# GpSimd masks the diagonal blocks and normalises x; statistics, weight sums and output-weight loads get new places in the plan

### What is the reference?

```python
x = x + layernorm(attention(layernorm(x), Wq, Wk, Wv, Wo, bo))
x = x + layernorm(ffn(layernorm(x), w1, w2, w3))

def quantize(w):                        # 5632 x 2048 weights
    gamma = mean(abs(w))
    return clip(round(w / (gamma + 1e-8)), -1.0, 1.0)
def ffn(x, w1, w2, w3):
    hidden = sigmoid(x @ quantize(w1).T) * (x @ quantize(w2).T)
    return hidden @ quantize(w3).T
# attention: q, k, v projections, rotary embedding on q and k, causal softmax
# (window for 30 heads, global for 2), then out @ Wo.T + bo
```

### Which lines change?

GpSimd now multiplies the diagonal blocks by the triangle (`mask`) and writes all normalised tiles of x (`norm`); both were VectorE's. All 12 local tiles are measured and normalised ahead of the blocks. In the plan, a tile's norm stands two or three blocks after its `stat` for the first two of a pair and one block after for the last two; the sums stand at blocks 2, 3 and 5 of a pair, nine of them in pair 13 and five in pair 14, and there are 50 instead of 44: six tiles of w2 are summed in the attention instead of beside w1. VectorE's `bn_aggr` waits for the norm that used the same statistics two tiles ago. GpSimd's DMA issues stand at blocks too (LATE), in one queue with its masks and norms, and the next pair's weights also wait for the last turned tile of x. Of the 16 output weights, which take the places of global keys, values and x, four are loaded when the global run before the last has ended, six when the values vg 13 are made, four at the last projection and two at the end of the last global run; before, these were none, four, four and eight. The products take the weights in the order of their loads. The turning of the second norm (`transposes2`) follows two groups of products later, and VectorE copies its result after two more bias sums.

```diff
@@ -104,26 +105,26 @@
     for p in range(NPAIR):
         at = []
         if p == 0:
-            at += [(0, "lnorm", 8), (0, "lstat", 10), (1, "lnorm", 9), (1, "lstat", 11),
-                   (2, "lnorm", 10), (3, "lnorm", 11)]
             at += [(4, "stat", 0), (4, "stat", 1), (6, "norm", 0), (6, "norm", 1),
                    (8, "stat", 2), (8, "stat", 3), (9, "norm", 2), (10, "norm", 3)]
-        else:
-            for i in ((6, 7, 8) if p == 1 else (0, 2, 4) if p < 5 else (0, 2, 4, 5)):
-                if na < NFC:
-                    at.append((i, "abs", na))
-                    na += 1
-        if p < 13:
+        slots = {0: (), 1: (6, 7, 8), 13: (1, 2, 3, 5, 6, 8, 9, 11, 12),
+                 14: (1, 3, 5, 7, 9)}.get(p, (2, 3, 5))
+        for i in slots:
+            at.append((i, "abs", na))
+            na += 1
+        if p == 0:
+            at += [(10, "stat", 4), (11, "stat", 5), (12, "norm", 4), (13, "norm", 5),
+                   (15, "stat", 6), (16, "norm", 6), (16, "stat", 7), (17, "norm", 7)]
+        elif p < 13:
             t = 4 * p + 4
-            c = {0: 4, 1: 2}.get(p, 0)
-            at += [(c + 7, "stat", t), (c + 8, "stat", t + 1), (c + 9, "norm", t),
-                   (c + 10, "norm", t + 1), (c + 11, "stat", t + 2), (c + 12, "norm", t + 2),
-                   (c + 12, "stat", t + 3), (c + 13, "norm", t + 3)]
+            c = 2 if p == 1 else 0
+            at += [(c + 6, "stat", t), (c + 7, "stat", t + 1), (c + 9, "norm", t),
+                   (c + 10, "norm", t + 1), (c + 12, "stat", t + 2), (c + 13, "norm", t + 2),
+                   (c + 14, "stat", t + 3), (c + 15, "norm", t + 3)]
         at.sort(key=lambda u: u[0])
         for i, kind, x in at:
             back.setdefault(base[p] + i, []).append((kind, x))
-    for i in range(na, NFC):
-        back.setdefault(base[14] + 10 + i - na, []).append(("abs", i))
+    assert na == NABS
...
+
+
+def late():
+
+
+    at = {}
+    for p in range(1, 15):
+        for kind, part in (("q", 1), ("k", 2), ("v", 2)):
+            b = DONEAT[kind, p - 1, part] + 1
+            if 2 <= p < 14:
+                b = max(b, NORMAT[4 * p - 1] + 1)
+            at.setdefault(b, []).append((kind, p))
+    for p in range(NBLK - 1):
+        at.setdefault(DONEAT["kg", p, 0] + 2, []).append(("table", p + 1))
+    end13 = [e for p, qc, e in RUNS[:-4] if p == 15][-1]
+    for b, tiles in ((end13 + 2, (8, 9, 10, 12)), (DONEAT["vg", 13, 0] + 1, (0, 1, 2, 3, 13, 14)),
+                     (DONEAT["v", 14, 2] + 1, (4, 5, 6, 7)),
+                     (RUNS[LASTG[1]][2] + 2, (11, 15))):
+        at.setdefault(b, []).extend(("wo", i) for i in tiles)
+    return at
+
+
+LATE = late()
+
+WORDER = [x for b in sorted(LATE) for kind, x in LATE[b] if kind == "wo"]
...
             for tt in range(8):
-                t.wait_ge(*v_ln.at(("xlt", "l", tt)))
+                t.wait_ge(*p_nrm.at(("l", tt)))
                 if tt >= 2:
                     t.wait_ge(*a_tr.at(("l", tt - 2)))
                 for k in range(16):
@@ -550,27 +581,27 @@
                 tc, hs = divmod(g, 4)
...
             t.wait_ge(*v_nrm.at(len(RUNS) - 1))
-            for pc in range(16):
-                if pc % 2 == 0:
-                    t.wait_ge(*l_wo[pc // 2].at("all"))
+            for i, pc in enumerate(WORDER):
+                if i % 2 == 0:
+                    t.wait_ge(*l_wo[i // 2].at("all"))
                 for g in range(6):
...
             for g in range(6, 32):
                 t.wait_ge(*v_wo.at(("add", g - 6)))
-                for pc in range(16):
+                for pc in WORDER:
                     m = wo_product(g, pc)
                 m.then_inc(*t_wo.up(g))
-                if g % 4 == 3:
-                    if g == 7:
+                if g % 4 == 1 and g >= 9:
+                    if g == 9:
                         t.wait_ge(*a_gam.at(0))
-                    transposes2(g // 4 - 1)
+                    transposes2(g // 4 - 2)
...
             t.wait_ge(*v_tr.at(("f", 3, 1)))
-            t.wait_ge(*v_wo.at(("add", 31)))
             for i, (n, th) in enumerate(up_order):
-                if i == 3:
+                if i < 6:
+                    t.wait_ge(*v_wo.at(("add", 26 + (i + 4) % 6)))
+                if i == 1:
+                    transposes2(6)
+                if i == 4:
                     transposes2(7)
                 if i == 4:
                     t.wait_ge(*v_tr.at(("f", 7, 1)))
...
                 v.wait_ge(*EV.last)
+                where, x = key
+                if x >= 2 or where == "g":
+                    v.wait_ge(*p_nrm.at((where, x - 2) if x >= 2 else ("l", x + 10)))
                 v.bn_aggr(SM[:, pp * 16:pp * 16 + 2], bnl(pp)).then_inc(
                     *v_ln.up(("var",) + key))
-
...
-            def mask(s):
-                x = EX3(s.n)[:, :, s.o:s.o + 128]
-                v.wait_ge(*a_exp.at(s.n))
-                v.tensor_tensor(x, x, TRI3, ALU.mult).then_inc(*v_msk.up(s.n))
-
...
-            def local_norm(tt):
-                if tt >= 10:
-                    v.wait_ge(*m_l[tt % 2].at(tt - 2))
-                elif tt >= 2:
-                    v.wait_ge(*t_tr.at(("l", tt - 2)))
-                norm(pstage[tt % 4], tt % 2, XLT[tt % 2], ("l", tt))
-
-            for tt in range(10):
+            for tt in range(12):
                 local_stat(tt)
-                if 1 <= tt <= 8:
-                    local_norm(tt - 1)
                 if tt == 8:
                     rope(BEFORE[1])
-            rope(BEFORE[2])
-            rope(BEFORE[3])
-            v.wait_ge(*l_c.at("all"))
+                if tt == 9:
+                    rope(BEFORE[2])
+                    rope(BEFORE[3])
             for b in range(NITER):
-                if 0 < b <= NBLOCK:
-                    for s in STEPS[2 * b - 2:2 * b]:
-                        if s.masked:
-                            mask(s)
...
             for tc in range(9):
                 if tc < 8:
                     add_bias(tc, 0)
-                if tc >= 2:
-                    xln2_tile(tc - 2)
                 if tc:
                     r1_tile(tc - 1)
                 if tc < 8:
                     add_bias(tc, 1)
                 if tc:
+                    if tc >= 2:
+                        xln2_tile(tc - 2)
                     xn_tile(tc - 1)
                 if tc < 8:
                     add_bias(tc, 2)
...
-            def out_weight(i):
-                g.dma_start(wo_t(i), d_wo.ap()[i, :, :]).then_inc(*l_wo[i // 2].up("all", 16))
-
-            g.wait_ge(*l_p[3].at(3))
-            pair_weight(2, 0)
-            pair_weight(1, 0)
-            g.wait_ge(*l_p[1].at(5))
-            pair_weight(0, 0)
...
+            def norm(src, pp, dst, key):
+                g.wait_ge(*a_ln.at(("rstd",) + key))
+                g.tensor_scalar(dst, src, S4(pp, 0), S4(pp, 3), ALU.subtract,
+                                ALU.mult).then_inc(*p_nrm.up(key))
+
+            def mask(s):
+                x = EX3(s.n)[:, :, s.o:s.o + 128]
+                g.wait_ge(*a_exp.at(s.n))
+                g.tensor_tensor(x, x, TRI3, ALU.mult).then_inc(*p_msk.up(s.n))
+
+            for tt in range(12):
+                if tt >= 10:
+                    g.wait_ge(*m_l[tt % 2].at(tt - 2))
+                elif tt >= 2:
+                    g.wait_ge(*t_tr.at(("l", tt - 2)))
+                norm(pstage[tt % 4], tt % 2, XLT[tt % 2], ("l", tt))
+                if tt == 1:
+                    pair_weight(2, 0)
+                    pair_weight(1, 0)
+                if tt == 3:
+                    pair_weight(0, 0)
+                if tt in (5, 6, 7):
+                    k = tt - 5
+                    g.dma_start((WQG, WKG, WVG)[k], srcs[k].ap()[15, :, :]).then_inc(
+                        *l_wg[k].up(0, 16))
             for dst, src in ((CG, d_cg), (SG, d_sg)):
                 g.dma_start(dst, src.ap()[:, 1024:1536]).then_inc(*l_cg.up(0, 16))
+            for b in range(NITER):
+                if 0 < b <= NBLOCK:
+                    for s in STEPS[2 * b - 2:2 * b]:
+                        if s.masked:
+                            mask(s)
+                for kind, x in BACK.get(b, []):
+                    if kind == "norm":
+                        q = PLACE["stat", x]
+                        g.wait_ge(*(m_g[x % 2].at(x - 2) if x >= 2 else m_l[x].at(x + 10)))
+                        norm(stage[q % 2], x % 2, XLT[x % 2], ("g", x))
+                for kind, x in LATE.get(b, []):
+                    if kind == "table":
+                        g.wait_ge(*v_rope.at(("out", "kg", x - 1, 0)))
+                        c0 = 1024 + x * 512
+                        for dst, src in ((CG, d_cg), (SG, d_sg)):
+                            g.dma_start(dst, src.ap()[:, c0:c0 + 512]).then_inc(
+                                *l_cg.up(x, 16))
+                    elif kind == "wo":
+                        if x < 4:
```

(78 more changed lines are left out.)

### What does the profiler show before the change?

One profiled execution on the slowest core, in us unless ns is written; L12 is line 12 of the kernel. 1 busy time (PEld: TensorE's weight loads), 2 busy tenths in 40 slices (PEclk: granted clock), 3 DMA queues, 4 the chain that ended last, 5 costly groups with the idle time before them and its releaser, 6 DMA issues.

```text
span 2122.1 us, 29126 instructions; the slowest of 8 cores (2110.7 to 2122.1 us)
## 1 busy us (share of the span) xinstructions
PE 1939.6 (91%) x10006; PEld 820.1 (39%) x10006; DVE 1313.2 (62%) x1816; ACT 631.8 (30%) x884; POOL 52.8 (2%) x96
## 2 busy tenths in 40 slices
PE   3885899989989999899789999998999999999998
PEld 2332333333333333333334444443444444444443
DVE  6664766677667676653246566666688885344546
ACT  3332555555545554555523311112000000000000
POOL 1000000000000000000100000000000000000000
PEclk9997999999999999999999999999999999999999
DMA  9769776888888888754754699989899995547816
GB/s 259 165 148 184 201 197 170 192 191 228 196 201 197 209 197 223 204 132 80 149 153 177 218 312 314 316 310 321 309 309 315 330 319 182 169 144 236 275 65 214
DMA packets 242462, 462.28 MB, mean 218 GB/s; under 512 B 166032, under 2 KB 166288, under 8 KB 202256
## 3 DMA queue, kind: packets, MB, share of 16 engines
q1 hardware_dynamic: 231760, 423.19, 65.2%
q0 software_dynamic: 10560, 37.23, 10.3%
HBM read 437.69 MB, written 16.78 MB: 214 GB/s over the span
## 4 chain that ended last, share of the span: by engine, by line
PE 53%; DMA 23%; DVE 14%; issue 4%; SPq 4%; ACT 2%; DVEq 0%; POOL 0%; ACTq 0%; POOLq 0%
PE pT L466 7%; PE pG L466 6%; DMA XA<-w_t 6%; DMA XS<-w_t 5%; PE pSA L598 4%; DVE BNL L640 4%; PE pSB L598 4%; DMA AUX<-x_glob 4%; DMA XS<-x_glob 3%; DVE AS L681 3%; PE pSA L618 3%; PE pSB L618 3%; SPq L1181 3%; PE pAV L504 3%; DMA AB<-wo_t 2%
## 5 line engine op out<-in xcount | busy, mean ns | idle before, releaser
L999 ACT ACTIVATE MID<-pSA,BIA 128x1024 bf16<-128x1024 f32 x212 | 221.9, 1047 | 345.7 <-PE pSA L486 308.0
L466 PE MATMUL pG<-XA,WQS 128*128 128x512 bf16 x1008 | 246.5, 387 | 11.7 <-DMA XA<-XL 6.1
L466 PE MATMUL pT<-XA,WQS 128*128 128x512 bf16 x944 | 236.5, 396 | 8.2 <-DVE MID L672 8.2
L999 ACT ACTIVATE MID<-pSB,BIA 128x1024 bf16<-128x1024 f32 (+1 forms) x212 | 207.2, 977 | 0.0
L681 DVE TENSOR_REDUCE AS<-XA 128x1 f32<-128x2048 f32 x88 | 199.3, 2278 | 0.0
L504 PE MATMUL pAV<-MID 128*64 128x512 bf16 (+1 forms) x600 | 112.2, 372 | 55.7 <-DVE MID L693 40.5
L598 PE MATMUL pSA<-MID,WQS 128*128 128x512 bf16 x736 | 162.6, 379 | 0.5 <-DVE SM L797 0.5
L508 PE MATMUL pDN<-MID,ONB 128*64 128x512 bf16 (+3 forms) x848 | 154.8, 366 | 0.0
L598 PE MATMUL pSB<-MID,WQS 128*128 128x512 bf16 x672 | 150.5, 382 | 0.0
L466 PEld LDWEIGHTS pG<-XA,WQS 128*128 128x128 bf16 x1008 | 93.0, 99 | 148.1 <-issue 53.8
L466 PEld LDWEIGHTS pT<-XA,WQS 128*128 128x128 bf16 x944 | 88.9, 101 | 145.9 <-issue 60.3
(11 more groups left out here) (237 smaller groups left out, 2698.8 us busy)
## 6 DMA issues: line engine op xcount, KB each, us to landing
XA<-w_t SPq DMA_DIRECT2D x151, 1024.0 KB, 10.6
XS<-w_t SPq DMA_DIRECT2D x69, 1024.0 KB, 7.4
AUX<-w_t SPq DMA_DIRECT2D x44, 1024.0 KB, 6.2
XS<-x_glob SPq DMA_DIRECT2D x28, 1024.0 KB, 7.1
AUX<-x_glob SPq DMA_DIRECT2D x28, 1024.0 KB, 6.3
WQS<-wk_t POOLq DMA_DIRECT2D x16, 512.0 KB, 9.4
XA<-x_glob SPq DMA_DIRECT2D x8, 1024.0 KB, 5.4
r<-XA SPq DMA_DIRECT2D x8, 1024.0 KB, 4.4
```

Of the source, the lines that this page charges most:

```text
L466: i = t.matmul(pF[g.index % 2], w[:, dc * 128:(dc + 1) * 128], x, start=(dc == 0), stop=(dc == NDC - 1))
L999: a.activation(EX3(n)[:, :, s.o:512], pS3[n % 2][:, :, s.o:512], AF.Exp, bias=(bg_c if s.p == 15 else bl_c)(s.qc, s.kt), scale=0.125).then ...
```

### What were the times without the change?

| what | value |
|---|---|
| time before, median of 3 | 2132.19 us (2128.92 to 2323.36) |
| the profiled execution's own time | 2123.64 us |
| its span, slowest core | 2122.1 us |
| busy share of TensorE (PE) | 91% |
| busy share of VectorE (DVE) | 62% |
| busy share of ScalarE (ACT) | 30% |
| busy share of GpSimd (POOL) | 2%, 96 instructions |
| chain that ended last | PE 53%, DMA 23%, DVE 14% |

### What happened to the run time?

The kernel now needs 7.0% more time.

The changed kernel took 2280.6 us (median), 1.0697 times the kernel before, with a 95% interval of 1.0644 to 1.075: about 7% slower. Some executions of either kernel ran slower with a lower granted clock in the records of the cores (2498.8 us at 0.85 for the changed kernel); the ratios and all comparisons leave those out.

A forecast was written before the change was run, and what follows sets the result against it. TensorE was taken to bound the attention, but not fully. Gains of 35, 13 and 2 us less 4 us at the start made 46 us: 2132 to 2086, called 2088 us, range 2062 to 2128 us.

The forecast's parts named there:

- I assume that a norm fits in it: In the attention: a norm on GpSimd was assumed to fit in one block of 4.4 us, with no row pricing GpSimd.
- The way to the other side: Attention: norm takes a whole block, masks queue, 4.4 us more in 13 pairs, start 10 us; 2176 us; slower by over 2%: 0.08.
- The start: Before the blocks: longer norms, with eight tiles passing through a ring of four buffers, should cost about 4 us.
- The gain of the masks: Twelve attention pairs: three quarters of 46.5 us of PE waits for masks and rotary results should go, about 35 us.
- 13 us from output weights loaded earlier: Output projection: ten weights loaded earlier and transposes put back return about half of 25.5 us lost, 13 us.
- 2 us were forecast for six loads fewer beside w1: Beside w1: six loads less, no more than 7 us can come, counted as 2 us.

### Why was the prediction wrong?

The forecast was about 2% faster, 2088 us out of 2132 us; measured were 2280.6 us, 7% slower (ratio 1.0697).

**The main cause is the normalisation on GpSimd, where it takes 5.4 times as long.** A norm of one tile takes 7.23 us there and 1.34 us on VectorE. With the norms alone put back on VectorE, at the places that the change gave them, the kernel was 1.0092 times the one before: 6 of the 7 points go with that one step. With the masks alone put back it was still 1.0604 times. That the length does it, and not the slowing of VectorE's additions beside a norm (1.28 us in the mean instead of 0.43 us), is read from the trace, where VectorE stands 8.55 us for a load shortly behind a slowed addition; no run separates the two.

**The step that failed first is "I assume that a norm fits in it", that is in a block.** A block of two attention steps is 62/14 = 4.4 us; the norm is 1.6 blocks long. Nothing in the profile priced arithmetic on GpSimd, whose 96 instructions were nearly all DMA issues, and the sum let a free engine count as a fast one. The Trainium skill, page "GPSIMD Engine Reference", section "Engine selection", says that GpSimd is about half as fast at elementwise work with two inputs and roughly at line rate with one. For the mask with two inputs the trace comes near that (665 ns against 274 ns, 2.4 times); for the norm, one tensor and two operands for each partition, it doesn't agree, and the measurement decides.

**The way to the other side was named, but its price was too small.** The prediction's counter-case said that masks would queue behind norms, 4.4 us a pair, 2176 us in all; its own 10 us for the slower start are missing in that sum, which should be 2186 us. That queue is real: with the masks alone back on VectorE a pair fell from 71.9 to 68.9 us. It also reaches further than PE: late masks end the pair's attention late, and VectorE stood 65.7 us in ten pairs before it could write it out, before the change 4.5 us. And the norm holds a staging buffer for 7 us. The next load starts later, VectorE stands before it in its order (171.0 us before loads in ten pairs, before the change 114.9 us), and rotary results come late: PE waited 70.3 us for them, before 4.4 us. Leaving out the loads for the sums of eleven pairs, with norms and masks still on GpSimd, brought a pair from 71.9 to 67.1 us; how much of that the long norms had caused is not shown, since the loads were not left out with the norms on VectorE. These routes are not shown to add up, nor to be all. Of the 88 us that ten pairs lost, 57 us were idle time and 31 us a lower granted clock (0.91 against 0.97) on the same products.

**The start was priced at 4 us and cost 22.5 us.** PE waited 52.9 us for norms of the local tiles, before 33.6 us. With the norms on VectorE again the same order of the start was 10 to 16 us shorter than before the change, in three runs.

**The gain of the masks was counted as time, and it isn't.** Three quarters of the 46.5 us that PE waited for masks and rotary results in twelve pairs were to return. With the norms and all places of before put back, and the masks on GpSimd, not one wait for masks was among PE's waits in ten pairs (34.3 us before), and rotary waits were 9.8 us; yet a pair took 63.9 us, before 63.1 us. PE now waited 40.8 us, before 16.3 us, for the attention to be written out of PSUM, which stands in VectorE's order behind statistics and their loads. The mask was only the instruction that stood next; VectorE's standing before loads was not touched (135.1 us in these ten pairs, before 114.9 us). That it sets the length of a pair is likely by the traces, but no run removed it with the norms on VectorE.

**Pairs 13 and 14 were left out of the sum.** Pair 13 gets nine sums beside the loads of ten output weights, and took 94.7 us instead of 58.0 us. With three sums it took 77.0 us, with three sums and the norms on VectorE 62.6 us, and with no sums there and the norms on VectorE 58.2 us, the early output weights kept. No run had the nine sums without the early weights, so it is open whether the two kinds of loads hinder each other. Pair 14 gets five sums and took 67.6 us instead of 54.9 us; with the norms on VectorE and its sums kept it took 65.1 and 67.1 us, without them 56.1 us, so there the sums are the loss.

**The output projection was right.** Forecast were 13 us from output weights loaded earlier and the second norm's transposes put later; from its first product to the first of the up projection it took 122.5 us instead of 133.6 us, 11.1 us less, with no wait for weights left (before, 3.9 us, and 6.4 us for the second norm). In the six other runs that kept this part of the change it took 120.6 to 121.1 us. Behind it another 8.1 us were gained, where 2 us were forecast for six loads fewer beside w1. Two pairs of runs with 44 and 50 sums, alike in the rest, differ by 0.4 and 3.1 us behind the attention, so the six loads explain a part at most, and the cause of the rest is open.

### What carries over to other kernels?

An idle engine is no free engine: before work moves there, its duration on that engine has to be known, and compared with the interval at which its buffers are needed again. In an engine that works in program order, waits must be followed to what stopped the engine; taking one waiting instruction out lets PE wait for the next one: 34.3 us for masks went, and the waits for the attention to be written out grew from 16.3 to 40.8 us. And work that is moved into a quiet stage has to be priced there too: five sums cost pair 14 about 11 us, which no term of the forecast counted.

### What did the hardware show beside that?

While GpSimd normalised, VectorE's addition of two SBUF tiles (128x512 bf16) took up to 4.91 us instead of 0.43 us, 1278 ns in the mean; VectorE's statistics, with one input, kept their 679 ns. The Trainium skill, page "GPSIMD Engine Reference", section "Specifications", names contention of the two engines for SBUF where a VectorE instruction has two SBUF inputs, which agrees. With the masks on VectorE beside norms on GpSimd, the masks too had a mean of 368 ns instead of 274 ns. The addition is not slowed evenly. In the changed kernel every addition that began within 4.5 us of a norm's start (21 of them) ended 2.3 us before the norm's end, whenever it had begun: those begun 0.45 us after the norm lasted 4.47 us, one begun 3.72 us after it 1.23 us. Those that began 4.6 us or more after the norm's start took their usual 0.43 us beside it. What the slowed additions cost PE no run isolates; with the loads for the sums left out they were as slow (1271 ns) and a pair was 4.8 us shorter. GpSimd's own norm took 7.23 to 7.26 us whether VectorE was busy beside it or stood.
